# A transposed second copy of the input in place of turns on TensorE

**Trace summary.** The page is one execution under the profiler, slowest core; times in us unless marked ns, Lnnn a source line. Parts: engine busy times, 40 slices in busy tenths (PEclk is TensorE's granted clock), DMA queues, the critical chain, the costliest instruction groups (busy, mean ns, idle before and its releaser), DMA issues. The chain is left out here.

```text
span 2807.2 us, 61447 instructions
## 1 busy us (share of the span) xinstructions
PE 2370.3 (84%) x24678; PEld 1633.7 (58%) x24678; DVE 1571.0 (56%) x1725; ACT 1159.1 (41%) x1697; POOL 1211.5 (43%) x644
## 2 busy tenths in 40 slices
PE   6999996178988989989899899999537888899899
PEld 2666565166777777767777677777424344444443
DVE  5978783155655656656566565666223344444445
ACT  5877771045545545555455554555111111111110
POOL 5876770046666757667576676758100000000000
PEclk9999996589999999999999999999555555555555
DMA  9998892348777777787777877777448999999998
GB/s 390 351 351 311 316 371 101 94 139 237 243 228 237 238 221 230 236 242 235 221 243 225 236 239 225 248 240 243 155 169 337 394 396 398 398 419 407 397 400 350
DMA packets 137910, 779.83 MB, mean 278 GB/s; under 512 B 18784, under 2 KB 40962, under 8 KB 50434
## 3 DMA queue, kind: packets, MB, share of 16 engines
q1 hardware_dynamic: 137634, 776.02, 78.8%
HBM read 485.76 MB, written 290.20 MB: 276 GB/s over the span
## 5 line engine op out<-in xcount | busy, mean ns | idle before, releaser
L932 POOL TENSOR_TENSOR b_x<-b_x,b_sl 128x1024 f32<-128x1024 f32 x256 | 605.6, 2366 | 600.4 <-ACT b_sl L918 600.4
L1007 DVE COPY b_xt<-b_pt 128x512 f32<-128x512 f32 x512 | 354.0, 691 | 383.4 <-PE b_pt L825 336.7
L861 PEld LDWEIGHTS b_z<-k_wscaled,b_xt 128*128 128x128 f32 x4096 | 545.9, 194 | 21.8
L861 PE MATMUL b_z<-k_wscaled,b_xt 128*128 (+1 forms) x4096 | 546.0, 276 | 0.0
L918 ACT ACTIVATE b_sl<-b_z 128x512 f32<-128x512 f32 x512 | 305.1, 596 | 578.4 <-PE b_z L861 563.9
L1187 DVE TENSOR_TENSOR x_x<-x_x,p_z 128x1024 f32<-128x1024 f32 x256 | 312.7, 1222 | 372.8 <-PE p_z L1111 372.8
L1111 PE MATMUL p_z<-p_g,k_inv_h 33*128 33x512 f32 x1024 | 460.8, 1079 | 1.2 <-ACT p_g L1092 1.2
L825 PE MATMUL b_pt<-k_ident,b_x 128*128 128x128 f32 x2048 | 328.8, 284 | 125.4 <-DVE b_xt L1007 123.3
L825 PEld LDWEIGHTS b_pt<-k_ident,b_x 128*128 128x128 f32 x2048 | 230.0, 143 | 243.6 <-DVE b_xt L1007 150.2
L1092 ACT ACTIVATE p_g<-p_pg 128x512 f32<-128x512 f32 x128 | 76.0, 597 | 596.6 <-PE p_pg L1084 513.7
L944 POOL TENSOR_TENSOR b_red<-b_red,b_q 128x512 f32<-128x512 f32 x248 | 316.8, 1277 | 0.3
(11 more groups left out here) (77 smaller groups left out, 1814.5 us busy)
## 6 DMA issues: line engine op xcount, KB each, us to landing
w_arena<-in_x SPq DMA_DIRECT2D x128, 1024.0 KB, 6.1
b_x<-in_x SPq DMA_DIRECT2D x128, 1024.0 KB, 6.7
x<-b_x SPq DMA_DIRECT2D x128, 1024.0 KB, 8.8
x_x<-x SPq DMA_DIRECT2D x128, 1024.0 KB, 10.1
out<-x_x SPq DMA_DIRECT2D x128, 1024.0 KB, 7.7
m_w<-in_w SPq DMA_DIRECT2D x17, 1024.0 KB, 6.7
b_y<-y SPq DMA_DIRECT2D x64, 264.0 KB, 9.4
t<-b_ts SPq DMA_DIRECT2D x256, 66.0 KB
```

The costliest lines, as they stand in the source:

```text
L861: mm = nc.tensor.matmul(z[:, i % 2, c * P:(c + 1) * P], xt[:, i % 2, c * P:(c + 1) * P], k["wscaled"][:, b], start=False, stop=True, skip_ ...
L932: nc.gpsimd.tensor_tensor(here, here, sl[:, J * a:J * (a + 1)], ALU.add).then_inc(added, 1)
L1007: nc.vector.tensor_copy(xt[:, i % 2], pt[:]).then_inc(turned_copied, 1)
```

**Old kernel.**

- median of 3 runs: 2808.25 us (2804.28 to 2813.24)
- profiled execution, its own time: 2808.96 us
- its span: 2807.2 us
- TensorE busy (PE): 2370.3 us, 84%
- VectorE busy (DVE): 1571.0 us, 56%
- ScalarE busy (ACT): 1159.1 us, 41%
- POOL busy: 1211.5 us, 43%
- HBM read / written: 485.76 MB / 290.20 MB
- second pass, first to last SiLU starts: 583.6 to 1966.0 us

**Task.**

```python
# layer 0
g = _gn(x)
res = g @ W_res + b_res
X_ft = rfft2(g);  out_ft = (X_ft of 2 x 16 x 16 modes) * (fw0, fw1)
x = x + silu(irfft2(out_ft) + res)
# layer 1: the statistics are those of the new x
g = _gn(x)
Yf = (rfftn(g) of 32 x 17 modes) * kernel
x = x + irfftn(Yf)
```

**Change tried.** The host hands in a second array `xt`, the same pixels as x with two columns' 64 channels on the 128 partitions. The turns, their PSUM bank and VectorE's copies go; half a chunk of `xt` (0.5 MB) is loaded at a time into four slots. VectorE's reduction covers both halves of a square (1024 floats in place of 512), and POOL's `collect` goes. The freed bank holds the modes of layer 1, whose matmuls are spread over eight steps in place of two bursts. The queue's order changes: x is loaded two chunks ahead in place of three, before the store of the finished chunk.

```diff
+        xt = t.sb("xt", [P, TSLOTS, J, BANK])          # TSLOTS = 4
-        pt = t.ps("pt", [P, BANK])
+        sx = t.ps("sx", [P, 512])
-        AFTER = {"forward": 6, "square0": 4, "square1": 6, "t_copy": 7, "reduce0": 7, "reduce1": 11, "fold": 11, "total": 12}
+        MODES_AT = {16 + 8 * n + i: (n, i) for n in range(2) for i in range(4)}
+        KEEP_AT = {20: 0, 28: 1}
+        AFTER = {"forward": 6, "square0": 4, "square1": 6, "t_copy": 7, "reduce0": 6, "reduce1": 8, "fold": 8, "total": 9}
 # SyncE
+                def xt_load(b, n, a):
+                    m = BLK * n + a
+                    sp.dma_start(xt[:, m % TSLOTS], xt_dram[b, n, :, a]).then_inc(xt_loaded[m % TSLOTS], 16)
+
+                def xt_next(b, n, a):
+                    v, m = divmod(BLK * (PER * b + n) + a + TSLOTS, BLK * PER)
+                    if v < B:
+                        sp.wait_ge(pixels, J * (BLK * (PER * b + n) + a + 1))
+                        xt_load(v, m // BLK, m % BLK)
...
+                        v, ahead = divmod(PER * b + n + SLOTS - 2, PER)
+                        if v < B and not (first and n < 2):
+                            sp.wait_ge(summed, PER * b + n - 1)
+                            sp.wait_ge(squared, 2 * (PER * b + n - 1))
+                            sp.wait_ge(x1_stored[(n - 2) % SLOTS], 16 * ((PER * b + n - 2) // SLOTS) + 16)
+                            load(v, ahead)
                         if not (first and n == 0):
                             x1_store(*before)
+                        xt_next(b, n, 0)
+                        if not (first and n == 0):
                             t_store(*before)
+                        xt_next(b, n, 1)
...
-                        if first and n == 0:
-                            load(0, SLOTS - 1)
-                        elif not (last and s + SLOTS - 1 >= UNIT):
-                            sp.wait_ge(summed, PER * b + n)
-                            sp.wait_ge(squared, 2 * (PER * b + n))
-                            sp.wait_ge(x1_stored[(n - 1) % SLOTS], 4 * 16 * b + 16 * ((n - 1) // SLOTS) + 16)
-                            ahead = n + SLOTS - 1
-                            load(*((b, ahead) if ahead < PER else (b + 1, ahead - PER)))
 # TensorE
-                        if i + 1 < STEPS:
-                            turn(b, half, i + 1)
-                        elif not last:
-                            turn(b if half == 0 else b + 1, 1 - half, 0)
+                        if j == 0:
+                            m = BLK * (UNIT * half + s) + a
+                            pe.wait_ge(xt_loaded[m % TSLOTS], 16 * (BLK * PER // TSLOTS) * b + 16 * (m // TSLOTS) + 16)
...
-                        pe.wait_ge(turned_copied, step + 1)
                         for c in range(4):
-                            mm = nc.tensor.matmul(z[:, i % 2, c * P:(c + 1) * P], xt[:, i % 2, c * P:(c + 1) * P], k["wscaled"][:, b],
+                            mm = nc.tensor.matmul(z[:, i % 2, c * P:(c + 1) * P], xt[:, m % TSLOTS, j, c * P:(c + 1) * P], k["wscaled"][:, b],
                                                   start=False, stop=True, skip_group_check=True)
...
-                        if i in BURST_AT and half == 0 and not first:
-                            pe.wait_ge(t_copied, chunk(b, half, (i - AFTER["forward"]) // SB) + 1)
-                            burst(b - 1, BURST_AT[i])
+                        if i in MODES_AT and half == 0 and not first:
+                            mode(b - 1, *MODES_AT[i])
 # POOL: collect is gone, add stays; VectorE:
-                    nc.vector.tensor_reduce(part[:, 2 * (s % SUB) + a], q[:, a, 0].rearrange("p (w c) -> p c w", c=C), AX.X, ALU.add).then_inc(reduced, 1)
+                    nc.vector.tensor_reduce(part[:, BLK * (s % SUB) + a], q[:, a].rearrange("p j (w c) -> p c (j w)", c=C), AX.X, ALU.add).then_inc(reduced, 1)
...
-                        nc.vector.tensor_copy(xt[:, i % 2], pt[:]).then_inc(turned_copied, 1)
 # host
+    xt = x.reshape(B, PER, P, J, BLK, WB // 2, P).transpose(0, 1, 6, 4, 3, 5, 2).reshape(B, PER, P, BLK, J, BANK)
```

More of the change, by code:

```diff
@@ L706, in units_in_line, with pixels0 @@
         body(b, half, b + half if b + half < B else None, b + 1 if half == 0 and b + 1 < B else None)
-def pixels0(nc, lay, k, x_dram, y_dram, x1_dram, t_dram, u_dram, spectrum, sq):
+def pixels0(nc, lay, k, x_dram, xt_dram, y_dram, x1_dram, t_dram, u_dram, spectrum, sq):
     SB = BLK * J
@@ L713, in pixels0 @@
     SUB = 4
+    TSLOTS = 4
     with Tiles(nc, "b") as t:
@@ L716, in pixels0 @@
         sl = t.sb("sl", [P, SB, BANK])
-        xt = t.sb("xt", [P, 2, BANK])
+        xt = t.sb("xt", [P, TSLOTS, J, BANK])
         q = t.sb("q", [P, BLK, J, BANK])
-        part = t.sb("part", [P, 2 * SUB, C])
-        red = t.sb("red", [P, WB + PER // SUB, C])
+        part = t.sb("part", [P, BLK * SUB, C])
+        red = t.sb("red", [P, PER // SUB, C])
         ts = t.sb("ts", [P, 2, BANK])
         u = t.sb("u", [P, HALF, ROWS, C])
-        pt = t.ps("pt", [P, BANK])
+        sx = t.ps("sx", [P, 512])
         z = t.ps("z", [P, 2, BANK])
@@ L727, in pixels0 @@
         loaded, x1_stored, t_stored = t.sems("loaded", SLOTS), t.sems("x1_stored", SLOTS), t.sems("t_stored", 2)
[L728 to L731, removed]
+        xt_loaded = t.sems("xt_loaded", TSLOTS)
+        names = ("pixels", "silu", "added", "summed", "t_copied", "squared", "reduced", "folded", "final", "u_loaded", "modes", "kept")
+        pixels, silu, added, summed, t_copied, squared, reduced, folded, final, u_loaded, modes, kept = (t.sem(n) for n in names)
         tab = k["cols_w1"][:].rearrange("p (a t m) -> p a t m", a=HALF, t=3)
-        total = red[:, 0:WB].rearrange("p w c -> p (w c)")
-        XIS = [range(0, KN // 2), range(KN // 2, KN)]
         NS = KN // 2 * L1.KYR
@@ L741, in pixels0 @@
         assert max(low_at) < STEPS
-        BURST_AT = {20: 0, 28: 1}
-        KEEP_AT = {21: 0, 29: 1}
-        AFTER = {"forward": 6, "square0": 4, "square1": 6, "t_copy": 7, "reduce0": 7, "reduce1": 11, "fold": 11, "total": 12}
+        MODES_AT = {16 + 8 * n + i: (n, i) for n in range(2) for i in range(4)}
+        KEEP_AT = {20: 0, 28: 1}
+        AFTER = {"forward": 6, "square0": 4, "square1": 6, "t_copy": 7, "reduce0": 6, "reduce1": 8, "fold": 8, "total": 9}
         TAIL = range(STEPS, STEPS + 9)
@@ L782, in body @@
                 def body(b, half, after, new):
-                    first, last = is_first(b), after is None
+                    first = is_first(b)
                     for s in range(UNIT):
@@ L788, in body @@
                             G.load(sp, new)
+                        v, ahead = divmod(PER * b + n + SLOTS - 2, PER)
[4 more added lines that the diff above has]
+                            load(v, ahead)
                         if not (first and n == 0):
                             x1_store(*before)
+                        xt_next(b, n, 0)
+                        if not (first and n == 0):
                             t_store(*before)
+                        xt_next(b, n, 1)
                         if s == 1 and not (first and half == 0):
                             u_load(b if half else b - 1, 1 - half)
-                        if first and n == 0:
-                            load(0, SLOTS - 1)
-                        elif not (last and s + SLOTS - 1 >= UNIT):
-                            sp.wait_ge(summed, PER * b + n)
-                            sp.wait_ge(squared, 2 * (PER * b + n))
-                            sp.wait_ge(x1_stored[(n - 1) % SLOTS], 4 * 16 * b + 16 * ((n - 1) // SLOTS) + 16)
-                            ahead = n + SLOTS - 1
-                            load(*((b, ahead) if ahead < PER else (b + 1, ahead - PER)))
                 G.load(sp, 0)
-                for n in range(SLOTS - 1):
+                for m in range(TSLOTS):
+                    xt_load(0, m // BLK, m % BLK)
+                for n in range(SLOTS):
                     load(0, n)
@@ L815, in _ @@
                 G.first_tensor(pe)
[L817 to L826, removed]
                 def forward(b, half, s):
@@ L837, in forward, with mode @@
                     mm.then_inc(summed, 1)
-                def burst(v, n):
-                    if n == 0:
+                def mode(v, n, i):
+                    if i == 0:
                         pe.wait_ge(u_loaded, 32 * (v + 1))
-                    else:
-                        pe.wait_ge(kept, 2 * v + 1)
-                    modes_of(nc, tp, u, tab, L1, XIS[n], True, True).then_inc(modes, 1)
+                        if not (is_first(v) and n == 0):
+                            pe.wait_ge(kept, 2 * v + n)
+                    xis = range(KN // 2 * n + 2 * i, KN // 2 * n + 2 * i + 2)
+                    mm = modes_of(nc, sx[:, 2 * i * L1.KYR:], u, tab, L1, xis, i == 0, i == 3)
+                    if i == 3:
+                        mm.then_inc(modes, 1)
                 def body(b, half, after, new):
@@ L864, in body @@
```

(28 more changed lines are left out.)

**Outcome.** Change in run time: +6.1%.

The changed kernel takes 2979.06 us (2971.0 to 2986.84, 4 runs) beside 2807.58 us before: a ratio of 1.0608, with a 95% interval of 1.0571 to 1.0645. It is 171 us slower, where 109 us less was forecast. The profiled execution took 2986.84 us, with a span of 2985.0 us.

The account below looks back on a forecast made before the run. The prediction took second-pass transfers as the new limit, at 10.0 to 10.1 us a chunk in place of about 11.0 us. Saving 0.85 us x 128 chunks = 109 us gave 2700 us, range 2600 to 2815 us.

Parts of the forecast that it names:

- 109 us less: Second pass over the image: 0.85 us saved in each of 128 chunks, all on the path, giving 2700 us.
- the transfers as the limit: Second pass: loads and stores become the new limit, 8.8 us a chunk by bytes, 11.2 us by busy shares.
- the awaited store: Second pass: the finished chunk's store, 8.8 us to land already, which the queue awaits before the next load.
- its worst case: Second pass: shares add up, the awaited store holds 11.2 us a chunk, 2835 us; chance of slower 0.15.
- the sum of the shares: Second pass: DMA busy time of 8.6 us a chunk now plus 2.6 us for added loads makes 11.2 us.
- the whole range: Whole kernel: a time from 2600 to 2815 us, around the predicted 2700 us.
- half way between two bounds: Second pass: 10.0 to 10.1 us a chunk, between 8.8 us by bytes and 11.2 us by shares.
- The engine side: Second pass: VectorE loses 2.8 us and gains 2.0 us a chunk; TensorE is left with 7.3 to 8 us.

**Why the prediction was wrong.**

**The main cause** is that the added loads of turned pixels make each store of x1 land later, in a loop of the queue that awaits every landing. SyncE issues a store and the loads of turned pixels, waits until that store has landed, and only then issues the next load of x and the next store. By the page's medians a landing takes 11.2 us, where it took 8.8 us before, and 8.9 us when the turned pixels are loaded only once and all else stays as changed. A round can't be shorter than a landing and 0.4 us of issue; measured are 12.2 us a chunk, where it was 10.8 us before. SyncE spent 880 of 1540 us in that wait.

The loop itself is not new. The diff puts the load ahead of the store within a round, but from one store to the next the kernel before did the same: store, landing, load, store. Its load, too, went out within 0.6 us of the landing in 103 of 124 rounds (116 of 124 after). So the loss comes apart into two parts: with the turned pixels loaded only once and the queue as changed, the kernel took 2724.1 us (one run), 84 us less than before, and loading them for every chunk adds 255 us; together that is the 171 us.

That this loop holds the round, and not the most that the DMA engines can carry, is shown by opening it, all bytes and arithmetic unchanged. With the store alone moved ahead of the wait, the kernel took 2698.5 us in place of 2979.1 us; with the order kept and the wait moved to a store one round older it took 2728.5 us. These are two different ways to have two stores under way, which neither kernel has, and both turn 6% slower than before into 3 to 4% faster. Even so the added bytes are not free: with the store first, loading the turned pixels for every chunk still costs 191 us over loading them once, with the DMA engines at 0.98 of their time.

By the Trainium skill, page "DMA: Bandwidth & Descriptors", section "Anatomy of one DMA — SWDGE (gpsimd) path", the DMA engines never wait on a semaphore: the wait happens on the sequencer that issues, before dispatch. The section is on transfers that GpSimd issues; the trace agrees for those that SyncE issues here: the loads of turned pixels need only TensorE to be done with their slot (SyncE waited 49 us for that in the pass), and yet in the rounds from 1349 to 1385 us none was issued in the 8.5 us that SyncE spent waiting for a store, while TensorE waited 290.6 us in the pass for them.

**The step that failed.** The prediction took the transfers as the limit and worked out their time from bytes and busy shares, 8.8 to 11.2 us a chunk, as if something were always queued. It named the awaited store, rightly as one that the queue awaits already, but only for its worst case and at its old landing time of 8.8 us, and let the sum of the shares (11.2 us) stand as the period. Two things were missing. The wait closes a loop (store, landing, load, next store), so a round takes at least a landing plus issues, even where the DMA engines have room; and the landing grew with the loads issued behind the store, from 8.8 to 11.2 us. In the loop the DMA engines ran dry for about 1.5 us in each of these rounds, at a share of 0 to 4 tenths in slices of 0.9 us. So the time lay above the whole range and above the worst case of 2835 us.

**With the loop opened the number comes out, in part by luck.** The prediction expected the share to be partly waiting that closes up under load, and 10.0 to 10.1 us a chunk and 2700 us. With the store first it is 9.98 us a chunk (1277.5 us for 128) and 2698.5 us, with the DMA engines at 0.98 and 364 GB/s. So the share did close up once more was queued. But that is the time of another kernel, with two stores under way, which was no part of the forecast; and half way between two bounds was a choice, not a sum. It doesn't rescue the forecast, but it shows the failed step to be the landing that the queue awaits, and not the bytes over the bandwidth.

**The engine side** nearly held. VectorE's reduction of 1024 floats measured 1.945 us for the 2.05 us forecast, and VectorE limited nothing. TensorE without its turns was put at 7.3 to 8 us a chunk; with the store first and the turned pixels loaded only once, a chunk took 8.5 us with TensorE busy for 195 of 200 us, 2507.9 us in all. That is 300 us less than before, but it holds both the arithmetic that was taken away and the second store under way; in the loop as it stands the arithmetic is worth 84 us.

**TensorE's clock** was granted at 0.86 on average from 1200 to 1400 us in the changed kernel, so part of that time at the lower of its two levels (1.2 and 2.4 GHz), and at 0.97 in the same stretch before. The engine had waited 41.1 us for turned pixels there. With the turned pixels loaded once and the store first, it was at 0.96 in that stretch with no other edit to TensorE's work, so the lower clock goes with the starved engine; what it adds to the loss by itself was not measured.

**What stays open.** The kernel with turns was not run with two stores under way, so what that alone would have given it is not known. The bytes alone have no time there either: the kernel before with 1 MB more to load in each chunk did not fit in SBUF. How the added loads lengthen a landing, and why single landings are awaited for up to 18.5 us with the added bytes gone, was not taken apart.

**What to carry to other kernels.**

When transfers are issued by one engine in program order, write down each loop that runs through a wait in it: issue, landing, next issue. Its period is at least the landing under the new load, however low the bytes over the bandwidth, and everything behind the wait in the program is held too. Such a loop can stand in the kernel already, and a change that only adds traffic lengthens its round. Here it paid to await a store's landing two rounds after its issue, or to issue its successor first. To see whether an order is new, follow it from one store to the next and not from the top of a round as written. In the trace of the queue's own waits, a store's landing at the top of the list and a DMA share that falls to nothing once a round are the signs.

**What the runs showed of the hardware.**

- The DMA busy share is no measure of the room that is left: the same bytes held the engines busy for 11.1 us a chunk at a share of 0.89 and for 9.4 us at 0.98. So part of the busy time at 0.89 was not needed once more was queued; what the engines did in it these traces don't show.
- The landing of a 1 MB store depends on what is issued with it: 8.9 us at the median without the loads of turned pixels and 11.2 us with them, in the same order of issue.
- A longer landing need not cost anything. The kernel that waits for an older store had the longest landing of all by the median, 12.4 us, and was 251 us faster than the one with 11.2 us.
